# Two 128-row tiles with their own experts in one slot of an expert stage, 142 slots for 156

### What does this kernel compute?

```python
x = x + _L0_conv_ref(_ln_c(x), w1, b1, w2, b2)      # x: (32, 128, 32, 32)
t = _to_tokens(x)                                   # 32768 tokens of 128 values
# _L0_ffn_ref(_ln_t(t)):
logits = xt @ Wr + br
probs = jax.nn.softmax(logits, axis=-1)
top_p, top_idx = jax.lax.top_k(probs, 2)
weights = top_p / top_p.sum(axis=-1, keepdims=True)
xe = xn[None, :, :] * ln_g[:, None, :] + ln_b[:, None, :]
h = jax.nn.gelu(jnp.einsum('end,edh->enh', xe, W1) + b1[:, None, :], approximate=False)
y = jnp.einsum('enh,ehd->end', h, W2) + b2[:, None, :]
out = (weights[:, :, None] * sel).sum(axis=1)       # sel: y of the two chosen experts
t = t + out
```

### Which lines change?

A tile has 128 rows instead of 256, and a slot holds two tiles in sequence, each with its own pair of experts and its own start row. Padding a pair's rows to a tile of 128 gives 256 + 28 = 284 tiles, 142 slots: 23 rounds of six and a last one of four. Each slot has two row loads instead of one. In layer 1 a matmul covers one tile (128 columns instead of 256), and the bias of layer 2 is a matmul per tile and expert. The table has one word of expert numbers for each slot and two start rows. All expert weights lie in one buffer at a fixed address, so that a register holds the whole address of a block of weights; the additions that make these addresses stand in runs (eight of layer 1, nine of layer 2) ahead of each tile's matmuls. The wait on `tile_out` ahead of layer 2 is gone, and two of the three products of layer 2 change places.

```diff
-TILE = 256
-HALVES = TILE // P
+TILE = P
+HALVES = 2
-SLOTS = TOKENS // TILE + NP
+SLOTS = (TOKENS // TILE + NP) // HALVES
-ROUNDS = SLOTS // UNROLL
-GROUP = 3
-WINDOW = GROUP + 1
-GROUPS = UNROLL // GROUP
-COLS = GROUPS * WINDOW
-ENTRY = GROUPS + UNROLL
-assert SLOTS % UNROLL == 0 and UNROLL % OUT_SLOTS == 0 and ROUNDS <= P and ROWS < 2 ** 24
-assert P * (E * E) ** WINDOW <= 2 ** 31 and (E * E) ** WINDOW <= 2 ** 24
+ROUNDS = -(-SLOTS // UNROLL)
+TAIL = SLOTS - (ROUNDS - 1) * UNROLL
+COLS = HALVES * UNROLL
+ENTRY = UNROLL + COLS
+assert TOKENS // TILE + NP == SLOTS * HALVES and 0 < TAIL < UNROLL and ROUNDS <= P and ROWS < 2 ** 24
+assert (E * E) ** HALVES <= 2 ** 24
...
+EXPERT_BYTES = 2 * P * 2
+BLOCK_BYTES = E * EXPERT_BYTES
+B2_BLOCK = 2 * FC
+WEIGHTS_AT = 16512
+EXPERT_DIGIT = [[6, 9], [0, 3]]
...
-        "slot": UNROLL * p[:, None] + (GROUP * np.arange(GROUPS)[:, None] + np.arange(-1, GROUP)[None, :]).reshape(1, COLS),
+        "slot": COLS * p[:, None] + np.arange(COLS)[None, :],
...
-        "packing": row(P * (E * E) ** (np.arange(COLS) % WINDOW)),
+        "packing": row((E * E) ** (np.arange(COLS) % HALVES)),
...
+        weights = sb("weights", [P, (B2_BLOCK + 1) * BLOCK_BYTES], mybir.dt.uint8)
+
+        def block_of(n):
+            return weights[:, n * BLOCK_BYTES:(n + 1) * BLOCK_BYTES].bitcast(F16)
+
+        w1, w2, b2hl = [block_of(c) for c in range(FC)], [block_of(FC + c) for c in range(FC)], block_of(B2_BLOCK)
+
+        def part_of(w, low):
+            return w.rearrange("p (e t h) -> p e t h", e=E, t=2)[:, :, low, :]
+
         residual = sb("residual", [P, IMAGES * HW])
 
-        w1, w2 = ([sb(f"{name}{c}", [P, E * 2 * P], F16) for c in range(FC)] for name in ("w1hl", "w2hl"))
-
-        def part_of(w, low):
-            return w[:].rearrange("p (e t h) -> p e t h", e=E, t=2)[:, :, low, :]
-
-        b2hl = sb("b2hl", [P, E * 2 * C], F16)
...
+        h32 = [take(HALVES * FF) for _ in range(2)]
+        hh = [[take(HALVES * FF // 2).bitcast(F16) for _ in range(2)] for _ in range(2)]
+        hl = [[take(HALVES * FF // 2).bitcast(F16) for _ in range(2)] for _ in range(2)]
...
-        def hidden(m, c):
-            return banks[:, 2 * m + c // 2, (c % 2) * TILE:(c % 2 + 1) * TILE]
+        def hidden(m, n, c):
+            return banks[:, 2 * m + n, c * P:(c + 1) * P]
...
-                engine.dma_start(rows_dram[bass.ds(start, TILE), :].rearrange("(a p) c -> p a c", p=P),
-                                 pad_tile[:].unsqueeze(1).broadcast_to([P, HALVES, ROW])).then_inc(written, 16)
+                engine.dma_start(rows_dram[bass.ds(start, TILE), :], pad_tile[:]).then_inc(written, 16)
...
-            def tile_rows(i, s):
-                start = sp.value_load(table[0:1, bass.ds(i * ENTRY + (GROUPS + s), 1)], min_val=0, max_val=ROWS - TILE)
-
+            def slot_rows(i, s):
                 wait(sp, returned[s % OUT_SLOTS], given_back(i - 1, s + OUT_SLOTS))
-                sp.dma_start(row_in[s], rows_dram[bass.ds(start, TILE), :].rearrange("(a p) c -> p a c", p=P)
-                             ).then_inc(row_loaded[s], 16)
+                for n in range(HALVES):
+                    start = sp.value_load(table[0:1, bass.ds(i * ENTRY + (UNROLL + HALVES * s + n), 1)],
+                                          min_val=0, max_val=ROWS - TILE)
+                    sp.dma_start(row_in[s][:, n, :], rows_dram[bass.ds(start, TILE), :]).then_inc(row_loaded[s], 16)
 
             for s in range(UNROLL):
-                tile_rows(0, s)
-            with sp.Fori(1, ROUNDS) as i:
+                slot_rows(0, s)
+            with sp.Fori(1, ROUNDS - 1) as i:
                 for s in range(UNROLL):
-                    tile_rows(i, s)
+                    slot_rows(i, s)
+            for s in range(TAIL):
+                slot_rows(ROUNDS - 1, s)
...
-                pe.wait_ge(row_loaded[slot], (i + s // UNROLL) * 16 + 16)
-
-                for a in range(HALVES):
-                    mm = pe.transpose(banks[:, 6 + s % 2, a * P:(a + 1) * P], row_in[slot][:, a, 0:C], ident)
+                pe.wait_ge(row_loaded[slot], (i + s // UNROLL) * (HALVES * 16) + HALVES * 16)
+                for n in range(HALVES):
+                    mm = pe.transpose(banks[:, 6 + s % 2, n * P:(n + 1) * P], row_in[slot][:, n, 0:C], ident)
                 mm.then_inc(tile_turned, 1)
 
-            def layer1(i, s, offsets):
+            chosen = [[[pe.alloc_register(f"expert{r}{n}{m}") for m in range(2)] for n in range(HALVES)] for r in range(2)]
+            def read_experts(i, s):
+                packed = pe.value_load(table[0:1, bass.ds(i * ENTRY + s, 1)])
+                for n in range(HALVES):
+                    for m in range(2):
+                        pe.reg_alu(chosen[s % 2][n][m], packed, EXPERT_DIGIT[n][m], ALU.arith_shift_left)
+                for n in range(HALVES):
+                    for m in range(2):
+                        pe.reg_alu(chosen[s % 2][n][m], chosen[s % 2][n][m], (E - 1) * EXPERT_BYTES, ALU.bitwise_and)
+
+            def address(expert, block, low, last_first):
+                register = pe.alloc_register()
+                base = WEIGHTS_AT + block * BLOCK_BYTES + low * (EXPERT_BYTES // 2) + (EXPERT_BYTES // 2 - 2) * last_first
+                pe.reg_add(register, expert, base)
+                return register
+
+            def weight(register, block, low, last_first):
+                more = WEIGHTS_AT + (EXPERT_BYTES // 2 - 2) * last_first
+                base = more + block * BLOCK_BYTES + low * (EXPERT_BYTES // 2)
+                at = pe.snap(register, donate=True, min_val=base, max_val=base + (E - 1) * EXPERT_BYTES,
+                             guaranteed_mod_val=base % EXPERT_BYTES, out_of_modulus=EXPERT_BYTES)
+                return weights[:, bass.ds(at - more, EXPERT_BYTES // 2)].bitcast(F16)
+
+            def layer1(i, s):
                 r = s % 2
                 pe.wait_ge(xl_ready, upto(i, s, more=1))
-                for m, off in enumerate(offsets):
+                for m in range(2):
                     wait(pe, gelu_ready, upto(i, s, 2, m - 1))
-                    for c in range(FC):
-                        o = hidden(m, c)
-                        hi, lo = w1[c][:, bass.ds(off, P)], w1[c][:, bass.ds(off + P, P)]
-                        pe.matmul(o, hi, xh[r], start=True, stop=False)
-                        pe.matmul(o, hi, xl[r], start=False, stop=False)
-                        mm = pe.matmul(o, lo, xh[r], start=False, stop=True)
+                    for n in range(HALVES):
+                        at = [[address(chosen[r][n][m], c, low, True) for low in range(2)] for c in range(FC)]
+                        xhn, xln = (a[r][:, n * P:(n + 1) * P] for a in (xh, xl))
+                        for c in range(FC):
+                            o = hidden(m, n, c)
+                            hi, lo = (weight(at[c][low], c, low, True) for low in range(2))
+                            pe.matmul(o, hi, xhn, start=True, stop=False)
+                            pe.matmul(o, hi, xln, start=False, stop=False)
+                            mm = pe.matmul(o, lo, xhn, start=False, stop=True)
                     mm.then_inc(h_ready, 1)
 
-            def layer2(i, s, offsets):
+            def layer2(i, s):
                 r = s % 2
 
-                for m, off in enumerate(offsets):
-                    both = banks[:, 4 + r, :].rearrange("p (n t c) -> p n t c", n=HALVES, t=2)[:, :, m, :]
-                    bias = b2hl[:, bass.ds(off, C)].unsqueeze(1).broadcast_to([P, HALVES, C])
-                    if m == 0:
-                        wait(pe, tile_out, upto(i, s, more=-1))
-                    pe.matmul(both, ones_hl, bias, start=m == 0, stop=False, skip_group_check=True)
+                for m in range(2):
                     pe.wait_ge(split_lo, upto(i, s, 2, m + 1))
-                    for c in range(FC):
-                        hi, lo = w2[c][:, bass.ds(off, C)], w2[c][:, bass.ds(off + C, C)]
-                        for n in range(HALVES):
-                            a, b = (part[r][m][:, c * TILE + n * P:c * TILE + (n + 1) * P] for part in (hh, hl))
-                            o = result(s, n, m)
+                    for n in range(HALVES):
+                        at_b2 = address(chosen[r][n][m], B2_BLOCK, 0, False)
+                        at = [[address(chosen[r][n][m], FC + c, low, False) for low in range(2)] for c in range(FC)]
+                        o = result(s, n, m)
+                        pe.matmul(o, ones_hl, weight(at_b2, B2_BLOCK, 0, False), start=m == n == 0, stop=False,
+                                  skip_group_check=True)
+                        for c in range(FC):
+                            a, b = (part[r][m][:, (n * FC + c) * P:(n * FC + c + 1) * P] for part in (hh, hl))
+                            hi, lo = (weight(at[c][low], FC + c, low, False) for low in range(2))
```

(86 more changed lines are left out.)

### What does the profiler show before the change?

The page is one execution under the profiler, slowest core; times in us unless marked ns, Lnnn a source line. Parts: engine busy times, 40 slices in busy tenths (PEclk is TensorE's granted clock), DMA queues, the critical chain, the costliest instruction groups (busy, mean ns, idle before and its releaser), DMA issues.

```text
span 1612.7 us, 47322 instructions
## 1 busy us (share of the span) xinstructions
PE 1324.5 (82%) x13620; PEld 1132.2 (70%) x13621; DVE 1255.3 (78%) x3711; ACT 781.7 (48%) x1542; POOL 727.6 (45%) x653
## 2 busy tenths in 40 slices
PE   2964666676676518999999999999999999999655
PEld 1333444444444317999999999999999999999644
DVE  5379999989989846888888788888788888788543
ACT  1364546556555414555555555555555555555333
POOL 0056565555655652444444444444444444445300
PEclk9975566665665658999999999999999999999876
DMA  6021232323323241111111111111111111110299
GB/s 182 14 92 56 103 106 94 115 100 98 117 99 99 78 123 45 48 43 45 44 44 43 47 44 42 45 46 44 46 43 42 44 42 44 44 35 21 88 389 361
DMA packets 98618, 131.28 MB, mean 81 GB/s; under 512 B 16029, under 2 KB 69429, under 8 KB 98587
## 3 DMA queue, kind: packets, MB, share of 16 engines
q1 hardware_dynamic: 64603, 73.34, 15.0%
q0 software_dynamic: 18608, 35.36, 6.6%
q10 hardware_dynamic: 15376, 22.19, 3.8%
HBM read 59.26 MB, written 58.45 MB: 73 GB/s over the span
## 4 chain that ended last, share of the span: by engine, by line
PE 70%; DVE 14%; issue 5%; DMA 5%; ACT 4%; SPq 1%; DVEq 1%; POOL 0%; POOLq 0%; ACTq 0%
PE banks L547 9%; PE banks L567 9%; PE banks L569 9%; PE banks L568 9%; PE banks L549 9%; PE banks L548 8%; PE banks L504 5%; DMA arena<-expert_out 3%; DVE arena L761 3%; PE banks L518 3%; PE banks L536 2%; PE banks L560 2%; PE banks L493 1%; DVE small L761 1%; DVE bn L828 1%
## 5 line engine op out<-in xcount | busy, mean ns | idle before, releaser
L1158 POOL DMA_INDIRECT expert_out<-arena x312 | 427.0, 1369 | 491.1 <-DVE arena L764 429.2
L569 PE MATMUL banks<-w2hl,arena 128*128 x2496 | 434.3, 219 | 0.0
L567 PE MATMUL banks<-w2hl,arena 128*128 x2496 | 434.3, 219 | 0.0
L568 PE MATMUL banks<-w2hl,arena 128*128 x2496 | 434.2, 219 | 0.0
L761 DVE TENSOR_TENSOR arena<-arena 128x1024 f16<-128x1024 f32 (+2 forms) x352 | 396.5, 1126 | 11.9
L1137 POOL DMA_INDIRECT sorted_rows<-arena,pos x256 | 262.1, 1024 | 286.8 <-issue 157.0
L713 ACT ACTIVATE arena<-banks 128x1024 f32<-128x1024 f32 x312 | 319.5, 1024 | 142.8 <-PE banks L549 142.2
L547 PE MATMUL banks<-arena,w1hl 128*128 128x256 f16 x1248 | 341.6, 274 | 1.7 <-issue 0.3
L549 PE MATMUL banks<-arena,w1hl 128*128 128x256 f16 x1248 | 341.4, 274 | 0.0
L548 PE MATMUL banks<-arena,w1hl 128*128 128x256 f16 x1248 | 341.4, 274 | 0.0
L1079 DVE CAST arena<-arena 128x1024 f16<-128x1024 f32 x312 | 215.7, 691 | 157.7 <-ACT arena L713 157.7
(11 more groups left out here) (136 smaller groups left out, 1855.8 us busy)
## 6 DMA issues: line engine op xcount, KB each, us to landing
arena<-sorted_rows SPq DMA_DIRECT2D x156, 132.0 KB, 2.2
arena<-in_x SPq DMA_DIRECT2D x32, 512.0 KB, 3.7
residual<-arena SPq DMA_DIRECT2D x32, 512.0 KB, 3.0
arena<-expert_out SPq DMA_DIRECT2D x32, 512.0 KB, 7.3
out<-arena ACTq DMA_DIRECT2D x32, 512.0 KB, 6.2
expert_out<-arena POOLq DMA_INDIRECT x312, 2.3
residual<-in_L_ffn_W ACTq DMA_DIRECT2D x8, 512.0 KB, 9.3
sorted_rows<-arena,pos POOLq DMA_INDIRECT x256
```

The costliest lines, as they stand in the source:

```text
L567: pe.matmul(o, a, hi, start=False, stop=False, skip_group_check=True)
L568: pe.matmul(o, a, lo, start=False, stop=False, skip_group_check=True)
L569: mm = pe.matmul(o, b, hi, start=False, stop=c == FC - 1, skip_group_check=True)
L1158: pool.indirect_dma_start(tokens_dram[:, :], bass.IndirectOffsetOnAxis(ap=row_in[s][:, n, TOKEN:TOKEN + 1].bitcast(U32), axis=0), expert_o ...
```

### How long did it take before?

| | before |
|---|---|
| median of 3 runs | 1616.53 us (1613.21 to 1618.26) |
| the profiled execution's own time | 1614.37 us |
| its span | 1612.7 us |
| TensorE matmul busy (PE) | 1324.5 us, 82%, 13620 instructions |
| TensorE weight load busy (PEld) | 1132.2 us, 70%, 13621 instructions |
| VectorE (DVE) | 1255.3 us, 78%, 3711 instructions |
| ScalarE (ACT) | 781.7 us, 48%, 1542 instructions |
| GpSimd (POOL) | 727.6 us, 45%, 653 instructions |
| 900 to 1100 us: PE, DVE, ACT, POOL busy | 199.62, 160.93, 102.37, 95.71 us, granted clock 1.00 |
| 700 to 1300 us: idle time of TensorE's weight loads | 5.1 us in 17 pieces, none behind another engine |

### What was expected?

The prediction took TensorE's array streaming in the expert stage as the limit: 14 slots fewer save 76 us, smaller terms nothing, so 1616.5 - 76 = 1540 us, range 1529 to 1562.

### What happened to the run time?

The kernel needs nearly the same time, 0.23% more.

The changed kernel takes 1618.42 us (median of 11 runs, 1614.34 to 1621.98), the kernel before 1614.22 us beside it; the ratio is 1.0023 with a 95% interval of 1.0012 to 1.0033. Forecast were 1540 us. Fourteen slots are gone, and the time with them isn't.

A forecast was written before the change was run, and what follows sets the result against it.

The forecast's parts named there:

- Fourteen slots less save 76 us: Expert stage: 142 slots of 5.78 us take 821 us where 156 cost about 897, 76 us less.
- Layer 1 with twice as many matmuls of half the columns costs the array almost nothing: Layer 1 of a slot: 48 matmuls of 128 columns take 2.65 us, 0.03 more than 24 of 256.
- TensorE's sequencer keeps up: Condition in each expert-stage slot: about 1.5 us of register work and table read leave 21 ns per array instruction.
- The strongest way to a slower end: Expert-stage slots of 7.3 us if runs stay unfused and array instructions cost near 22 ns; kernel about 1760 us; slower: 0.05.
- The milder form: Expert stage: part of the register work shows as a gap after each table read; sets the upper end, 1562 us.
- the pads and the table: Between the stages: half the pad rows and wider table steps come to nothing, give or take 3 us.

### Why was the prediction wrong?

Forecast were 1540 us, range 1529 to 1562; measured were 1618.42 us.

The main cause: at the start of every slot TensorE's sequencer read one word of the table and split it into four expert numbers with eight single register operations, 1.24 us of its time in one burst up to the first transpose, then two more and one run of address additions ahead of layer 1, while the array had 0.93 us of matmuls given out. So the array stood idle 0.62 us in every slot (58.5 us in 94 slots). With the read and the eight operations spread over layer 1, and no work taken away, the kernel took 1534.81 us instead of 1618.42.

**Fourteen slots less save 76 us: right, once the pause is away.** The prediction reckoned 142 slots of 5.78 us for 156 of 5.75. In the kernel with the read and the digit operations spread the expert stage, from the first to the last turn of rows, was 815.6 us; before the change 891.3 us. That is 75.7 us less.

**Layer 1 with twice as many matmuls of half the columns costs the array almost nothing: right.** Fifteen of them take 0.84 us, 56 ns each; with the read and the digit operations spread a slot was 5.81 us with TensorE busy throughout, 0.03 above the forecast.

**TensorE's sequencer keeps up: wrong, and this is the step that failed.** It failed in two ways.

- The size. The prediction took 32 to 36 ns for a register operation, the length of its record. The time from one start to the next is 92 to 96 ns, and six of them added at the slot's start cost 101 ns each in the kernel's time. Eight digit operations are 0.74 us, not 0.27. The records' starts were in the trace of the kernel before, where single operations one after another were 92 to 97 ns apart as well.
- The form. It compared sums over a slot: about 1.5 us of register work and table read in 5.78 us. By the sum the sequencer has time to spare even at the true prices: the same work, spread, fits in slots of 5.81 us with no wait, and six more operations in the middle of layer 2 left the time at 1616.51 us, against 1618.42 without. The sum even fell: from 700 to 1300 us the kernel before has 4496 records of register operations, 43 a slot where the prediction took 32, and the changed kernel has 2656 in 94 slots, 28 a slot. What counts is the longest burst against the work the array has ahead of it, here 0.93 us of matmuls of 128 columns at the slot's start. Before the change the table was read at every third slot, with 0.5 us for the word, and the first transpose's weight load came 0.93 us after the operation with the word's address, without a pause (1008.178 and 1007.247 us). The digit operations stood in pairs ahead of one expert's matmuls, and the address operations mostly one by one between matmuls of layer 1 that took 109 ns each.

**The strongest way to a slower end: the fused runs fail and an array instruction costs the sequencer up to 22 ns. Neither happened.** The runs fused, two records each, 16 a slot. From the second record of an address run, over the 24 weight loads and matmuls behind it, to the start of the next run are 0.159 us (1004.715 to 1004.874 us), so an array instruction costs under 7 ns. The prediction spent its doubt on the cheap part.

**The milder form, a gap after each table read, was the right mechanism with a wrong price.** It set the upper end of the range at 1562 us, 0.15 us a slot; the measured gap is four times that. The read alone isn't it: with only the eight digit operations moved away and a read at each slot's start, the kernel took 1539.80 us. With only the read moved it took 1567.66 us. So moving the one gives back 78.6 us, the other 50.8 and both together 83.6, as a burst against a fixed reserve lets expect: the two don't add. The 1567.66 us were 8 us above the forecast for that run; its slots away from the loop's branch were as expected, 5.93 us, and the two next to it 6.35 and 6.20.

**Where the saving went, in us,** by the periods from one turn of rows to the next: 14 periods less of 5.75 are -80.5; 141 periods of 6.36 instead of 5.75 are +86.1; together +5.6, and the stage went from 891.3 to 896.9. The period around the loop's branch, once a round, grew more than the others, from 5.99 to 6.83 us where they went from 5.74 to 6.31 (medians), which is about 6 of the 86. The branch belongs to the same burst: its operations stand directly ahead of the table read, and with the read and the digit operations spread the period around it is 5.84 against 5.81. Ahead of the stage 1.7 us were saved and behind it 0.8, so the span grew by 3.1 us, from 1612.7 to 1615.7. The expectation that the pads and the table would come to nothing within 3 us held.

### What carries over to other kernels?

When a change makes an engine's sequencer do more between two instructions of the engine, read the distance between the starts of its records, not their length, and add up the longest unbroken run of them. Compare that run with the time of the work already given out at that point, and not the sums over a loop's body. A read of a table and its decoding for step s + 1 can stand anywhere in step s: cut in pieces below the reserve, it was free here.

### What was not expected of the hardware?

- Register operations of TensorE's sequencer: records of 32 to 36 ns, 92 to 96 ns from start to start. A fused one: records of 37 to 79 ns, 137 ns to the next fused one right behind it. A table read: record 302 ns, 355 to 428 ns to the next operation (median 360), and 114 ns for the fused operation with its address.
- What the sequencer had given out ahead was the same in both kernels when the slot's read began, wherever no branch stood just ahead of it: 16 weight loads and 17 matmuls at the operation with the word's address, 33 instructions and 0.93 us (105 slots of the changed kernel, 23 of the one before), and 14 weight loads at the read itself. The Trainium skill (Advanced Engine Details and Errata, Engine Queue Depths) has a depth of 64 for TensorE, with the note that tiling complicates it; here the sequencer was at about half of it, and for this kernel the measurement decides. That a full queue is what holds it is inferred from the even 0.726 us between the runs.
- Weight loads and matmuls are nearly free for the sequencer: 24 of them within 0.159 us, a fused operation included, under 7 ns each.
